# A four-layer graph network on one core: the DMA queue's order, a fused rectifier, and three engine orders

## The diff under test

1. In SyncE's loop, each tick now issues all loads (x3, dense rows two ticks ahead, masks, types and edge rows two or three ticks ahead) before the three kinds of store; before, the stores and their waits came first.
2. L1: `relu(y + b) + x` becomes `max(y, -b) + x` in one VectorE operation that reads PSUM, and the missing `b` is added by one more bf16 matmul (`add_bias`, 128x512) into the sum's bank, dense and edge alike. ScalarE's activation and VectorE's separate addition go. The constants for it are prepared once.
3. Orders: PE in b0 (turn_v earlier) and e1 (turn first), ACT in e1 (turn first), DVE in b0 (mix late) and b3.0 (tail last).

```diff
-        "b0": "sum 5 first 1 2 3 turn_v turn 0".split(),
-        "e1": "sum 4 first 2 3 turn_v turn 0 1".split(),
+        "b0": "sum 5 first turn_v 1 2 3 turn 0".split(),
+        "e1": "turn sum 4 first 2 3 turn_v 0 1".split(),
...
-        "e1": "early mix sum 4 first tails 2 3 turn_v norm turn 0 1".split(),
+        "e1": "turn early mix sum 4 first tails 2 3 turn_v norm 0 1".split(),
...
-        "b0": "mix sum early 5 first fold tail 2 turn_v norm edge_fold 0 1 3 edge_tail".split(),
+        "b0": "sum early 5 first fold tail 2 turn_v norm edge_fold 0 1 3 mix edge_tail".split(),
...
-        "b3.0": "early mix turn_v sum 0 fold 4 first tail edge_tail norm edge_fold 1".split(),
+        "b3.0": "early mix turn_v sum 0 fold 4 first edge_tail norm edge_fold 1 tail".split(),
...
             for t in range(-3, NT):
-                if t >= 0:
-                    if t - 1 in started and started[t - 1] // ND == L31:
-                        dense_x3_load(started[t - 1])
-                    for name, u, k in steps_at(t, (2,)):
-                        if name == "b3.1":
-                            edge_x3_load(u)
-                    if t - 3 in started:
-                        dense_store(started[t - 3])
-                    for name, u in tails_at(t):
-                        if name in INTO:
-                            sp.wait_ge(*s[name]["out"].at(u))
-                            sp.dma_start(edge_rows(tables[INTO[name]], u, N), eo[u % 2]
-                                         ).then_inc(e_stored.of(u), 16)
...
+                if t - 1 in started and started[t - 1] // ND == L31:
+                    dense_x3_load(started[t - 1])
+                for name, u, k in steps_at(t, (2,)):
+                    if name == "b3.1":
+                        edge_x3_load(u)
+                if t + 2 in started:
+                    dense_load(started[t + 2])
                 for name, u, k in steps_at(t + 1, (0,)):
                     if name in QUICK:
                         mask_load(name, u)
...
-                if t + 2 in started:
-                    dense_load(started[t + 2])
+                if t >= 0:
+                    for name, u, k in steps_at(t, (0,)):
+                        if name == "a0":
...
+                    if t - 3 in started:
+                        dense_store(started[t - 3])
+                    for name, u in tails_at(t):
+                        if name in INTO:
...
                 elif layer in (L1, L2):
+                    if layer == L1:
+                        add_bias(bank, R_FIN)
                     for j in range(G):
-                        last = te.matmul(tile(bank, j), tile(pt, j), wt[:, CEN if layer == L1 else HALFC, :], start=True, stop=True)
+                        last = te.matmul(tile(bank, j), tile(pt, j), wt[:, CEN if layer == L1 else HALFC, :], start=layer == L2,
+                                         stop=True, skip_group_check=True)
...
                     bank = bank_for(5, a["out"].at(u))
+                    add_bias(bank, R_FIN)
                     for j in range(G):
-                        last = te.matmul(tile(bank, j), tile(epT[u % 2], j), wt[:, CEN, :], start=True, stop=True)
+                        last = more(tile(bank, j), tile(epT[u % 2], j), wt[:, CEN, :])
...
-                    sc.activation(pT[gd % 2], banks[1], ACT.Relu, bias=col(BFIN)).then_inc(d1["relu"].sem, 1)
...
-                    sc.activation(epT[u % 2], banks[6], ACT.Relu, bias=col(BFIN)).then_inc(a["act2"].sem, 1)
...
+                elif layer == L1:
+
+                    dve.wait_ge(*d1["proj"].at(i))
+                    dve.wait_ge(*d["copied"].at(gd))
+                    dve.wait_ge(*d["summed"].at(gd - 2))
+                    ve.scalar_tensor_tensor(pT[gd % 2], banks[1], derived[:, NEGF:NEGF + 1], xT[gd % 3], ALU.max, ALU.add
+                                            ).then_inc(d1["relu"].sem, 1)
...
-                if layer == L1:
-                    dve.wait_ge(*d1["relu"].at(i))
-                    ve.tensor_tensor(pT[gd % 2], pT[gd % 2], xT[gd % 3], ALU.add).then_inc(d1["leak"].sem, 1)
...
-                        dve.wait_ge(*s["e1"]["act2"].at(u))
-                        ve.tensor_tensor(epT[u % 2], epT[u % 2], exT[u % 3], ALU.add).then_inc(s["e1"]["leak"].sem, 1)
+                        dve.wait_ge(*s["e1"]["joined"].at(u))
+                        if u >= 2:
+                            dve.wait_ge(*s["e1"]["summed"].at(u - 2))
+                        ve.scalar_tensor_tensor(epT[u % 2], banks[6], derived[:, NEGF:NEGF + 1], exT[u % 3], ALU.max, ALU.add
+                                                ).then_inc(s["e1"]["leak"].sem, 1)
```

More of the change, by code:

```diff
@@ L242, in gnn_kernel @@
         derived = sb("derived", [P, 24])
-        (W13, W23, G13, BSW, CEDGE, HBIAS_R, HBIAS_Z, ONE, EPSC, DOT0, DOT1, LC0, LC1, TID, ALGAM, REST, NEGZ) = (
-            0, 1, 2, 3, 4, 5, 6, 7, 8, 10, 12, 14, 15, 16, 17, 18, 19)
+        (W13, W23, G13, BSW, CEDGE, HBIAS_R, HBIAS_Z, ONE, EPSC, DOT0, DOT1, LC0, LC1, TID, ALGAM, REST, NEGZ, NEGF) = (
+            0, 1, 2, 3, 4, 5, 6, 7, 8, 10, 12, 14, 15, 16, 17, 18, 19, 23)
         neg_half = sb("neg_half", [P, G])
@@ L247, in gnn_kernel @@
         ones_bf = sb("ones_bf", [P, EB], BF16)
-        R_SKIP, R_A, R_B, R_Y0, R_Y1, R_OUT, R_ACT, R_HN = range(8)
-        split = sb("split", [P, 8, P + 2], BF16)
+        R_SKIP, R_A, R_B, R_Y0, R_Y1, R_OUT, R_ACT, R_HN, R_FIN = range(9)
+        split = sb("split", [P, 9, P + 2], BF16)
         gated = sb("gated", [P, 2, P + 2])
@@ L331, in gnn_kernel @@
         d0 = signals("layer", "skip zc ez zq sq1 red1 ln1 rstd1 v turned_v act leak", ND)
-        d1 = signals("layer", "proj relu leak", ND)
+        d1 = signals("layer", "proj relu", ND)
         d2 = signals("layer", "gate_r gate_z hn tr tz m n diff leak e", ND)
@@ L342, in gnn_kernel @@
                                 "v turned_v act leak summed sq red ln rstd out", NE),
-            "e1": signals("edge", "weighted turned_d copied_d turned_s copied_s pooled act scanned joined act2 leak summed "
+            "e1": signals("edge", "weighted turned_d copied_d turned_s copied_s pooled act scanned joined leak summed "
                                 "sq red ln rstd out", NE),
@@ L426, in gnn_kernel @@
         block = ctx.enter_context(nc.Block())
-        N_WEIGHTS = 46
+        N_WEIGHTS = 47
         @block.sync
@@ L474, in _ @@
             load(gamma_row, gamma3[0].partition_broadcast(P))
-            for c, a in ((0, bs), (2, bv), (3, bias3[0]), (5, beta3[1]), (6, beta0), (7, b_hh[2 * H:3 * H]), (8, beta3[0]), (9, bias3[1])):
+            for c, a in ((0, bs), (2, bv), (3, bias3[0]), (5, beta3[1]), (6, beta0), (7, b_hh[2 * H:3 * H]), (8, beta3[0]), (9, bias3[1]), (10, final_b)):
                 load(bias_row[:, c, :], a.unsqueeze(0))
@@ L572, in _ @@
                         edge_loads(name, u)
-                if t + 2 in started:
-                    dense_load(started[t + 2])
+                if t >= 0:
+                    for name, u, k in steps_at(t, (0,)):
+                        if name == "a0":
+                            sp.wait_ge(*gathered_d.at(u))
+                            sp.dma_start(edge_rows(xd0, u, 0), exd[u % 4]).then_inc(xd0_stored.of(u), 16)
+                    if t - 3 in started:
+                        dense_store(started[t - 3])
+                    for name, u in tails_at(t):
+                        if name in INTO:
+                            sp.wait_ge(*s[name]["out"].at(u))
+                            sp.dma_start(edge_rows(tables[INTO[name]], u, N), eo[u % 2]
+                                         ).then_inc(e_stored.of(u), 16)
             dense_done(sp, L31)
@@ L794, in dense_sum @@
                 elif layer == L1:
-                    pe.wait_ge(*d1["leak"].at(i))
+                    pe.wait_ge(*d1["relu"].at(i))
                 elif layer == L2:
@@ L898, in edge_e1 @@
                     pe.wait_ge(*a["scanned"].at(u))
-                    bank = bank_for(6, a["act2"].at(u))
+                    bank = bank_for(6, a["leak"].at(u))
                     te.matmul(bank, wt[:, FX, :], exT[u % 3], start=True, stop=True)
@@ L1132, in xT_free @@
                     layer, i = divmod(gd - 3, ND)
-                    act.wait_ge(*(d1["leak"].at(i) if layer == L1 else d2["e"].at(i) if layer == L2
+                    act.wait_ge(*(d1["relu"].at(i) if layer == L1 else d2["e"].at(i) if layer == L2
                                   else d4["proj"].at(i) if layer == L31 else d["summed"].at(gd - 3)))
@@ L1214, in dense_first @@
                     sc.activation(m[:, 7, :], wide_rows(1)[:, :, P], ACT.Exp, bias=got(NEGZ), scale=-1.0).then_inc(d0["ez"].sem, 1)
-                elif layer == L1:
-                    act.wait_ge(*d1["proj"].at(i))
-                    pT_free(gd)
-                    sc.activation(pT[gd % 2], banks[1], ACT.Relu, bias=col(BFIN)).then_inc(d1["relu"].sem, 1)
```

(14 more changed lines are left out.)

## The program it belongs to

```python
def _L1_gnn_ref(x, edge_index, edge_weight, pool_w, pool_b, final_w, final_b):
    src, dst = (edge_index[0], edge_index[1])
    msg = x[src] * edge_weight[:, None]
    pooled = jax.nn.relu(msg @ pool_w.T + pool_b)
    aggregate = jax.ops.segment_max(pooled, dst, num_segments=x.shape[0])
    aggregate = jnp.maximum(aggregate, 0.0)
    h = jnp.concatenate([x, aggregate], axis=-1)
    out = jax.nn.relu(h @ final_w.T + final_b)
    return out
...
x = _layernorm(x + _L1_gnn_ref(x, edge_index, edge_weight, ...), axis=-1)
```

## The kernel as it stood

| what | before |
|---|---|
| median of 3 runs | 4212.15 us (4211.98 to 4218.58) |
| the profiled execution: its time, its span | 4218.03 us, 4216.2 us |
| TensorE matmul (PE) busy | 3512.9 us (83%) |
| VectorE (DVE) busy | 2880.7 us (68%) |
| ScalarE (ACT) busy | 2125.2 us (50%) |
| GpSimd (POOL) busy | 2099.1 us (50%) |
| share of the chain that ended last: PE, DVE, ACT, DMA | 50%, 19%, 8%, 6% |
| PE idle before the transposes of xr, ended by the DMA xr<-table, whole span | 128.5 us |

### Profiler output for the unedited kernel

How to read it: one execution, slowest core, us unless ns; L and a number is a source line. 1 busy time by engine, 2 the same in 40 slices (tenths; PEclk the granted TensorE clock), 3 DMA queues, 4 the chain that set the end, 5 groups by cost and what they waited for, 6 DMA issues and landing times.

```text
span 4216.2 us, 65317 instructions
## 1 busy us (share of the span) xinstructions
PE 3512.9 (83%) x21452; PEld 2712.6 (64%) x21452; DVE 2880.7 (68%) x5211; ACT 2125.2 (50%) x4915; POOL 2099.1 (50%) x2218
## 2 busy tenths in 40 slices
PE   4999995778888798888799987777777888998997
PEld 4888885766666665555455554446766666886776
DVE  5666656666766677777677774455557887777897
ACT  2555553455555576655455543334434444664454
POOL 5666667777300164666445554445760000772566
PEclk8999997899999999999999998898778999998999
DMA  3444453333333465444344444345764565885453
GB/s 100 138 142 138 138 122 57 73 105 112 114 111 110 134 195 150 129 136 137 113 113 128 131 121 123 113 117 175 210 186 146 170 175 159 256 254 163 119 147 111
DMA packets 598038, 587.50 MB, mean 139 GB/s; under 512 B 70851, under 2 KB 431955, under 8 KB 597668
## 3 DMA queue, kind: packets, MB, share of 16 engines
q1 hardware_dynamic: 541260, 496.96, 39.2%
q0 software_dynamic: 56448, 86.36, 8.6%
HBM read 381.07 MB, written 206.27 MB: 139 GB/s over the span
## 4 chain that ended last, share of the span: by engine, by line
PE 50%; DVE 19%; ACT 8%; issue 7%; POOL 7%; DMA 6%; SPq 2%; DVEq 0%; ACTq 0%; POOLq 0%
PE psum L714 25%; PE psum L698 6%; DMA xr<-table 5%; POOL kept L601 5%; PE psum L702 3%; DVE agg L1678 3%; DVE xo L1602 2%; DVE dsm L1582 2%; PE psum L767 2%; PE psum L811 2%; DVE mid L1722 1%; PE psum L769 1%; PE psum L770 1%; POOL dsm L618 1%; DVE esm L1582 1%
## 5 line engine op out<-in xcount | busy, mean ns | idle before, releaser
L601 POOL DMA_INDIRECT kept<-table,row_at x784 | 799.4, 1020 | 1001.5 <-DMA table<-eo 779.8
L1582 DVE TENSOR_REDUCE dsm<-xo 128x4 f32<-128x512 f32 x490 | 333.6, 681 | 393.7 <-ACT xo L1252 393.5
L1252 ACT ACTIVATE xo<-psum 128x512 f32<-128x512 f32 x490 | 291.7, 595 | 468.0 <-PE psum L714 388.3
L698 PE MATMUL psum<-ident,xr 128*128 128x128 f32 x1960 | 322.1, 290 | 158.0 <-DMA xr<-table 128.5
L1602 DVE TENSOR_TENSOR xo<-psum,dsm 128x512 f32<-128x512 f32 x490 | 336.9, 688 | 135.9 <-ACT dsm L1197 78.1
L702 PE MATMUL psum<-split,ones_bf 128*128 128x512 bf16 x637 | 257.0, 403 | 203.5 <-DVE xT L1637 74.2
L698 PEld LDWEIGHTS psum<-ident,xr 128*128 128x128 f32 x1960 | 245.3, 150 | 238.0 <-DMA xr<-table 156.5
L714 PE MATMUL psum<-wt,xT 128*128 128x128 f32 x2352 | 396.9, 297 | 0.0
L714 PEld LDWEIGHTS psum<-wt,xT 128*128 128x128 f32 x2352 | 372.7, 213 | 18.6 <-issue 3.6
L1205 ACT COPY xT<-psum 128x512 f32<-128x512 f32 x490 | 281.0, 573 | 55.7 <-PE psum L698 55.6
L678 POOL DMA_INDIRECT out_x<-kept,end_at x196 | 197.6, 1008 | 181.2 <-DVE kept L1609 121.2
(11 more groups left out here) (334 smaller groups left out, 9271.0 us busy)
## 6 DMA issues: line engine op xcount, KB each, us to landing
table<-xo SPq DMA_DIRECT2D x392, 256.0 KB, 2.1
xr<-table SPq DMA_DIRECT2D x392, 256.0 KB
exd<-table SPq DMA_DIRECT2D x294, 256.0 KB, 4.6
table<-eo SPq DMA_DIRECT2D x196, 256.0 KB
x<-table SPq DMA_DIRECT2D x147, 256.0 KB
mask<-same_row SPq DMA_DIRECT2D x245, 128.0 KB
xr<-in_x SPq DMA_DIRECT2D x98, 256.0 KB
out_x<-xo SPq DMA_DIRECT2D x98, 256.0 KB, 2.3
```

What stands on the lines that cost most here:

```text
L601: gp.indirect_dma_start(out=kept[:, G * u + j, :], out_offset=None, in_=table, in_offset=bass.IndirectOffsetOnAxis(ap=rows_at[:, G * u + j ...
L698: last = te.transpose(bank[:, j * P:(j + 1) * P], rows_in[:, j, :], ident[:, :])
L1252: sc.activation(flat(xo[gd % 3]), banks[sum_bank(gd)], ACT.Square, scale=INV_ROOT).then_inc(d["sq"].sem, 1)
L1582: ve.tensor_reduce(to, squares, AX, ALU.add).then_inc(signal.sem, 1)
```

## Expected

TensorE's fixed order was taken to set the pace. Gains of 55 (xr wait, e2), 15 (clock), 25 (waits elsewhere) and 10 (e1 turn), minus 30 (bias matmuls), gave 75 us: 4137 us, range 4070 to 4215, 8 in 10.

## Measured

Faster: a run takes 3.5% less time than it did.

The changed kernel takes 4067.34 us (median of 6 runs, 4064.05 to 4073.53) against 4215.36 us for the kernel before (6 runs, 4209.53 to 4226.25): ratio 0.9646, 95% interval 0.963 to 0.9663, 148 us faster. The profiled executions have spans of 4216.2 and 4064.4 us, 151.8 us apart.

A forecast was written before the change was run, and what follows sets the result against it.

The forecast's parts named there:

- e1: Edge pass stretch where L1 ends and L2 begins; turning first in TensorE's order there may give 10 us.
- the clock in e2: In e2, TensorE's clock of 0.95 and long matmuls after the wait: some 15 us come back without the stops.
- the bias matmuls: 147 new matmuls on TensorE, about 379 ns each, 56 us; idle time in b0 and e1 absorbs some, 30 us charged.
- The queue in e2: In e2, loads put first in SyncE's queue remove most of TensorE's 60.7 us wait for xr: 55 us gained.
- The queue elsewhere: Outside e2, 68 us more of such waits, partly true dependence at a layer's beginning: 25 us taken as gain.
- TensorE's order sets the pace: Where the change acts, TensorE's fixed order bounds: busy 82% of b0, 86% of later e1, 85% of e2.
- The fused rectifier: ScalarE loses 147 activations, said not to bound; VectorE's operation count for L1 stays: no gain counted.
- The engine orders: Turning first in e1 may give 10 us; the other orders were put at nothing.
- The way to the other side: Bias matmuls cost full 56 us, TensorE in e2 waits for VectorE, only 25 us return: 4243 us; slower overall 0.14.

## Afterwards

### Why the prediction came out too small

The direction and the main mechanism were right; 75 us were forecast and 148 measured, so the time came out 2.7 us below the range. The main cause of the measured gain is one ring in the second half of e2, closed by the order in which SyncE issues its transfers: VectorE's last output, its store, the load of the dense rows written behind that store, TensorE's transpose of them, and VectorE's next output. Putting the load of those rows ahead of the stores and changing nothing else took that stretch from 419.0 to 324.7 us and the kernel to 0.9712 of its time: 103 us between the profiled executions, some 120 by the ratio, of 148. What failed are sizes of terms: the clock in e2 (15 us for 34), the bias matmuls (30 us charged, about 5 found in the profiles), and two terms put at nothing, VectorE's order in b3.0 (24.7 us) and the rectifier taken off ScalarE (some 13 us in b0). In the other direction, 25 us were expected from the queue outside e2 and about 6 came; without this error the forecast would have been farther off.

**The queue in e2: right mechanism, too small.** The prediction took 55 us of waiting for the load and 15 us of clock, 70 in all; e2 gave 94.8 + 5.0 = 99.8 us. Two terms were mis-sized. The wait was read in a window that ended 37 us before the stretch did: from the 2170th to the 2907th microsecond TensorE waited 75.9 us for these rows, not the 60.7 us counted to the 2870th, and in the second half of e2 alone its idle time fell by 60 us. The clock was the larger error, 34 us of busy time instead of 15. The prediction had looked at one long group only. In fact the groups right behind the wait all ran long: transposes of xr at 331 ns against 273 after, the 512-column group at 821 against 611, the eight matmuls behind it at 310 against 275. A stall in a ring costs the stall and the slow work behind it, which is in the ring too. The Trainium skill ("TensorE: Matmul & The Clock Gate", "What's actually happening") says that the throttled clock is the default and activity releases it; the trace agrees, with a granted clock of 0.90 in this stretch before and 0.98 after. The same page of the Trainium skill, section "HAM oscillation — how this bites in real kernels", tells of a kernel in which the work behind every DMA wait starts at the low clock. This trace agrees only in part: of the 25 waits for dense rows in this stretch, 15 had the four transposes behind them at 1.11 or 1.12 us (one of them behind a wait of 3.53 us), and 10 had them at 0.66 to 0.68 us (one of them behind a wait of 2.92 us).

**The queue elsewhere: 25 us forecast, about 6 found.** The prediction charged part of the remaining waits for dense rows as time. With the queue's order changed alone all but 0.6 us of them were gone, and the beginning of e1 gained 5.7 us, the rest next to nothing. In a3.0 and s3.0 the wait for the load (42.4 us) turned into one for ScalarE's copy (49.8 us), because GpSimd's gathers, one each 1.25 us, set the pace there; the stretch took 279.5 us before and 281.9 with the queue's order alone. A wait counts only where its releaser lies on the chain of that stretch.

**The bias matmuls: 30 us charged, about 5 found.** The full price of 56 us took 379 ns for each, which is how long one of them lasts. The next matmul starts 0.22 us after its start, and 69 of them in b0 make TensorE busy only 10.4 us longer. Of that nothing reached the time in b0: the stretch took 570.3 us with them and 571.7 without, and the whole kernel 0.9646 and 0.9643 of the time before. Only the beginning of e1, where TensorE was busy 92% of the time, was 5.4 us shorter without them, in one profile of each and within the noise of the whole. "TensorE's order sets the pace" was the step that failed in b0: TensorE was busy 82% there, but of the chain that ended last its five largest lines held only 49.5%, the rest went mostly through ScalarE, VectorE and gaps between instructions, and the added matmuls fell into TensorE's waits.

**The fused rectifier: nothing forecast, some 13 us found in b0.** ScalarE's activations were said not to bound. With the fused form alone the 70 dense units in b0 took 571.2 instead of 584.3 us. In the chain that ended last, ScalarE's rectifier and the projection that feeds it had 3.4% and 7.0% of that stretch before; with the fused form alone the projection had 3.0%, the rectifier was gone, and VectorE's fused operation had 2.6%. That the rectifier had been on the chain is thus shown; how the 13 us divide between it and the clock (granted 0.98 before, 0.99 after) was not taken apart. Over the whole kernel the fused form alone is worth only 0.2%, some 8 us: its constants delay the first dense unit by about 3 us, and the profile has a further 5 us lost in the first 98 dense units, for which no cause was looked for.

**The engine orders: 10 us given to e1, nothing to the others.** It was the other way round: with the old orders put back into the changed kernel, e1's beginning lost 4 us and b3.0 24.7 us. In b3.0 VectorE had written the output ahead of the rows that TensorE transposes next. With the output put last, TensorE's wait for these rows fell from 46.8 to 33.8 us, and its busy time by 8 us, at a granted clock of 0.98 instead of 0.95. The prediction gave no reason for putting this order at nothing.

**The way to the other side** had the matmuls at full price and TensorE standing for VectorE instead. Neither happened: leaving the matmuls out changed nothing beyond the noise, and e2 gave back 99.8 us. What does make the kernel slower was not on the list: the new engine orders under the old queue, 1.0133 of the time before, against 0.998 with the old orders. Turning first in e1 then closes the ring through the load there as well (TensorE's waits for it rise from 134.1 to 222.9 us), and in b3.0, where the output is put last, the load hangs behind a later store: that stretch took 416.1 us against 391.9 with the old orders, and the loads of dense rows held 24.7% of its chain against 2.6%. The parts of this change don't add: with the queue's new order the new engine orders are worth some 18 us by the ratios and 26.6 us between the profiled executions; under the old queue they cost some 65 and 90 us.

### What to carry to other kernels

On a queue that issues in program order, a load written behind a store waits for that store's producer, and where the load's consumer feeds that producer, this is a ring; look for it in the chain of waits (store, load, transpose, output, store), and price it by its period, the slowed clock behind the stall included, not by the consumer's wait alone. Price an added matmul by when the next one can start, not by how long it lasts. Before counting a wait as gain, look at what the chain of that stretch goes through: in a pass paced by gathers 42 us of it were worth nothing. Tune an engine's order again after the order of loads has changed, and not before, since the same order can gain under one and lose under the other.

### What the runs showed of the hardware

With TensorE 75% busy (315.9 of 419 us) and stopped for xr about once every two ticks, its granted clock had a mean of 0.90, and the same two groups in the chain took 1.71 us each where they later took 0.86 and 0.90, about the ratio of its two levels, 1.2 and 2.4 GHz. A 128x512 bf16 matmul lasted 0.38 us, but the next one started 0.22 us after its start, so durations of single matmuls don't add up to busy time: 69 of them added 10.4 us, not 26.
